# Wide attention with one score pass, row-wise softmax and 128x128 transposes of the normalised weights

**Trace summary.** One profiled execution on the slowest core, in us unless ns is written; L12 is line 12 of the kernel. 1 busy time (PEld: TensorE's weight loads), 2 busy tenths in 40 slices (PEclk: granted clock), 3 DMA queues, 4 the chain that ended last, 5 costly groups with the idle time before them and its releaser, 6 DMA issues. The chain is left out here.

```text
span 2129.5 us, 41568 instructions
## 1 busy us (share of the span) xinstructions
PE 1559.2 (73%) x15933; PEld 913.5 (43%) x15933; DVE 1151.1 (54%) x2306; ACT 888.5 (42%) x1518; POOL 635.2 (30%) x520
## 2 busy tenths in 40 slices
PE   3683584499999722969899588548888888989726
PEld 1452354133333422944456255313444444444525
DVE  2573584588887135549542457335555555555144
ACT  1351362177777421311354235223545455555304
POOL 2011113000000052727444000112455445545215
PEclk8896796599999855979999779756999999999857
DMA  8523312322120070210000000031121212211202
GB/s 219 135 74 84 90 55 67 80 42 38 36 39 15 1 264 0 79 32 0 1 1 2 0 2 2 21 109 33 43 54 32 53 32 51 52 32 25 79 11 58
DMA packets 118170, 108.87 MB, mean 51 GB/s; under 512 B 21888, under 2 KB 100904, under 8 KB 117224
## 3 DMA queue, kind: packets, MB, share of 16 engines
q1 hardware_dynamic: 115560, 101.43, 18.2%
q0 software_dynamic: 2432, 4.99, 0.9%
HBM read 58.64 MB, written 27.99 MB: 41 GB/s over the span
## 5 line engine op out<-in xcount | busy, mean ns | idle before, releaser
L1806 DVE TENSOR_REDUCE ta_mxp<-ps 128x1 f32<-128x401 f32 x512 | 264.3, 569 | 264.7 <-PE ps L1721 261.9
L2225 DVE TENSOR_REDUCE ac_mxp<-ps 128x2 f32<-128x802 f32 x256 | 239.7, 986 | 63.0 <-PE ps L2148 61.2
L2251 ACT ACTIVATE w<-ps 128x512 f32<-128x512 f32 (+1 forms) x416 | 215.1, 604 | 89.6 <-PE ps L2164 76.7
L1829 ACT ACTIVATE ta_prob<-ps 128x2048 f32<-128x2048 f32 (+1 forms) x112 | 196.5, 1755 | 120.6 <-PE ps L1761 120.6
L2148 PE MATMUL ps<-kflat,ac_qb 48*128 48x401 bf16 x512 | 111.6, 360 | 52.4 <-DMA kflat<-kd 27.5
L1757 PE MATMUL ps<-qxf,ta_k 32*128 32x256 f32 (+1 forms) x1664 | 133.6, 405 | 12.8 <-ACT ta_shiftT L1847 9.2
L1721 PE MATMUL ps<-ta_kb,ta_qb 96*128 96x401 bf16 x512 | 130.4, 355 | 13.4 <-DMA ta_kb<-ta_kh 12.7
L1893 POOL TENSOR_TENSOR yT<-ta_prob 128x1024 f32<-128x1024 f32 x40 | 94.0, 2351 | 138.5 <-ACT ta_prob L1829 117.4
L2164 PE MATMUL ps<-ac_qb,kflat 50*128 50x256 bf16 x768 | 123.7, 280 | 12.2 <-ACT w L2251 4.9
L1893 POOL TENSOR_TENSOR z<-ta_prob 128x1024 f32<-128x1024 f32 x40 | 94.1, 2353 | 107.1 <-ACT ta_prob L1829 87.4
L2184 PE MATMUL ps<-w,vflat 128*32 128x256 f32 (+1 forms) x1664 | 121.0, 408 | 0.5 <-ACT w L2251 0.5
(11 more groups left out here) (367 smaller groups left out, 3479.3 us busy)
## 6 DMA issues: line engine op xcount, KB each, us to landing
ta_kb<-ta_kh SPq DMA_DIRECT2D x128, 100.1 KB
ta_kb<-ta_kl SPq DMA_DIRECT2D x64, 100.1 KB
kflat<-kd SPq DMA_DIRECT2D x32, 150.1 KB
v<-p_vt SPq DMA_DIRECT2D x16, 256.0 KB, 3.2
a_vs<-v SPq DMA_DIRECT2D x32, 128.0 KB, 2.7
e_wi<-in_e_in SPq DMA_DIRECT2D x1, 4096.0 KB, 13.4
e_wd<-in_e_down SPq DMA_DIRECT2D x2, 2048.0 KB, 16.0
kd<-c_part SPq DMA_DIRECT2D x36, 100.0 KB, 2.3
```

The lines of the kernel that those rows point to most:

```text
L1806: v.tensor_reduce(mxp[:, qt * G + g, c:c + 1], k.ps[:, turns.bank(slot), 0:401], AX.X, ALU.max).then_inc(scores_read.s, 1)
L1829: a.activation(prob[0:rows, n % 3, :, 0:w], k.ps[0:rows, 2:6, 0:w], ACT.Exp, scale=scale).then_inc(exp_done.s, 1)
L2225: v.tensor_reduce(mxp[:, :, j // 4, j % 4], k.ps[:, 2 * (m % 2):2 * (m % 2) + 2, 0:401], AX.X, ALU.max).then_inc(scores_read.s, 1)
L2251: a.activation(prob[0:rows, slot(s, u), :], k.ps[0:rows, 4 + n % 3, :], ACT.Exp, scale=scale).then_inc(exp_done.s, 1)
```

**Starting point.**

| What | Value |
|---|---|
| Time, median of 3 runs (lowest to highest) | 2134.96 us (2133.04 to 2138.66) |
| The profiled execution's own time | 2131.44 us |
| Its span in the profile | 2129.5 us |
| Granted TensorE clock, mean of the span | 0.854 |
| Busy over the span: PE / DVE / ACT / POOL | 1559.2 / 1151.1 / 888.5 / 635.2 us |
| Row maxima of the stage (L1221, VectorE) | 64 instructions, 686 ns each, started between 1026.2 and 1150.9 us |
| Stretch 1022 to 1165 us (the stage), PE / DVE / ACT / POOL busy | 135.35 / 53.03 / 73.79 / 66.69 us of 143.00, granted clock 0.96 |

**Reference program.**

```python
def _L1_attn_ref(x, w_qkv, w_fproj, b_fproj, w_out, b_out):
    ...
    scale = DIM_HEAD ** (-0.5)
    ...
    q = q * cos + rotate_half(q) * sin + fenc
    k = k * cos + rotate_half(k) * sin + fenc
    dots = jnp.einsum('bhid,bhjd->bhij', q, k) * scale
    attn = jax.nn.softmax(dots, axis=-1)
    out = jnp.einsum('bhij,bhjd->bhid', attn, v)
    out = out.transpose(0, 2, 1, 3).reshape(b, n, INNER)
    return out @ w_out.T + b_out
```

**Modification.**

`stage_wide` is replaced by `stage_turned`, again with 32 steps of two heads (here `rows = 64`, `mask = None`, so PG = 1 and NS = NP = 32). The scores are made once, queries on the partitions, into two alternating pairs of PSUM banks. ScalarE takes the exponential in four pieces of 128x256, each with its row's negated maximum as the bias and with the row sums from the accumulator (`accum_out`). VectorE inverts the sums, GpSimd multiplies each 128x256 piece of the exponentials by its column of inverses in place, TensorE transposes the eight 128x128 blocks of the two heads, and ScalarE (head 0) and VectorE (head 1) copy 128x512 each from PSUM to SBUF for the value matmul. VectorE copies the result out. The layout for this case and the core of the new function:

```diff
-                stage_wide(nc, k, "a2", 64 ** -0.5, q2, k2, v2, sub(w1, W1, "q"), o2)
+                stage_turned(nc, k, "a2", 64, 64, 64 ** -0.5, None, q2, k2,
+                             lambda b, t, j, g: v2[:, 2 * b + t, j * P + g * 64:j * P + (g + 1) * 64], o2, w1)
...
+    RP, RT = 4, 6
+    by_act = [u for u in range(2 * NP) if (u % 4 == 0 if mask == "causal" else u % 2 == 0 and mask is None)]
+    by_vec = [u for u in range(2 * NP) if u not in by_act]
...
+                def plain_scores(i):
+                    if i > 1:
+                        pe.wait_ge(exped.s, exped.at(i - 1))
...
+                    for qt, c, n in lay["q"]:
+                        for h in range(2):
+                            b, j, g, r = head(2 * i + h)
+                            qs = q[r:r + D, j, b * N + qt * P:b * N + (qt + 1) * P]
+                            bank = k.ps[:, 2 * (i % 2) + h, :]
+                            ins = pe.matmul(bank[:, c:c + n * P], qs, kk[r:r + D, j, b * N:b * N + n * P],
+                                            start=(mask != "causal"), stop=True, skip_group_check=True)
+                    ins.then_inc(scores.s, 1)
+
+                def turn(i):
+                    pe.wait_ge(scaled.s, scaled.at(i + 1))
+                    for h in range(2):
+                        u = 2 * i + h
+                        if u > 2:
+                            pe.wait_ge(*mover(u - 3))
+                        for qt, t, c in lay["turned"]:
+                            c0 = at_q[qt][0] + t * P
+                            ins = pe.transpose(k.ps[:, 4 + u % 3, c:c + P], prob[:, i % RP, h, c0:c0 + P], k.ident[:, :])
+                        ins.then_inc(turned.s, 1)
+
+                def weigh(i):
...
+                    for n, (t, c, w, o) in enumerate(lay["weigh"]):
                         for h in range(2):
+                            b, j, g, r = head(2 * i + h)
+                            ins = pe.matmul(k.ps[r:r + rows, 7, o:o + w], val(b, t, j, g),
+                                            pt[:, (2 * i + h) % RT, c:c + w], start=(n == 0), stop=(n == 1),
+                                            skip_group_check=True)
+                    ins.then_inc(weighed.s, 1)
+
+                for i in range(NP + 4):
+                    if i < NP:
+                        plain_scores(i)
+                    if 0 <= i - 3 < NP:
+                        turn(i - 3)
+                    if 0 <= i - 4 < NP:
+                        weigh(i - 4)
...
+                for i in range(NP + 5):            # VectorE
+                    if i < NP:
+                        maxima(i)
+                    for u in (2 * i - 6, 2 * i - 5):
+                        if u in by_vec:
+                            move(u)
+                    if 0 <= i - 1 < NP:
+                        invert(i - 1)
+                    if 0 <= i - 5 < NP and (i - 5) % PG == PG - 1 and mask != "after":
+                        store((i - 5) // PG)
...
+                def exponent(i):                   # ScalarE
+                    a.wait_ge(negmax.s, negmax.at(i + 1))
...
+                    for h in range(2):
+                        for qt, c, n in lay["q"]:
+                            ins = a.activation(prob[:, i % RP, h, c:c + n * P], k.ps[:, 2 * (i % 2) + h, c:c + n * P], ACT.Exp,
+                                               bias=negm[:, i % 2, h, qt:qt + 1], scale=scale,
+                                               accum_out=sums[:, i % 2, h, qt:qt + 1])
+                    ins.then_inc(exped.s, 1)
...
+                for i in range(NP + 5):
...
+                    for u in (2 * i - 6, 2 * i - 5):
+                        if u in by_act:
+                            move(u)
+                    if i < NP:
+                        exponent(i)
...
+                for i in range(NP):                # GpSimd
+                    g_.wait_ge(inverted.s, inverted.at(i + 1))
+                    for h in range(2):
+                        for qt, c, n in lay["q"]:
+                            o = prob[:, i % RP, h, c:c + n * P]
+                            ins = g_.tensor_scalar(o, o, inv[:, i % 2, h, qt:qt + 1], None, ALU.mult)
+                    ins.then_inc(scaled.s, 1)
```

More of the change, by code:

```diff
@@ L1109, in stage_project_rotary, with blocks_of, stage_turned, head @@
     act.passed(len(vunits))
[L1112 to L1119, removed]
+def blocks_of(mask):
+    if mask is None:
+        return dict(cols=512, q=((0, 0, 2), (1, 256, 2)), turned=((0, 0, 0), (1, 0, 128), (0, 1, 256), (1, 1, 384)),
+                    weigh=((0, 0, 512 // 2, 0), (1, 256, 256, 0)))
+    if mask == "causal":
+        return dict(cols=384, q=((1, 0, 2), (0, 256, 1)), turned=((0, 0, 0), (1, 0, 128), (1, 1, 256)),
+                    weigh=((0, 0, 256, 0), (1, 256, 128, 128)))
+    return dict(cols=512, q=((0, 0, 2), (1, 256, 2)), turned=((0, 1, 0), (1, 1, 128), (0, 0, 256)),
+                weigh=((1, 0, 256, 0), (0, 256, 128, 0)))
+def stage_turned(nc, k, name, rows, D, scale, mask, q, kk, val, out, home=None):
+    G = P // rows
+    PG = G // 2
+    NS = B * H // G
+    NP = NS * PG
+    RP, RT = 4, 6
+    lay = blocks_of(mask)
+    W = lay["cols"]
+    at_q = {qt: (c, n * P) for qt, c, n in lay["q"]}
+    TW = len(lay["turned"]) * P
+    by_act = [u for u in range(2 * NP) if (u % 4 == 0 if mask == "causal" else u % 2 == 0 and mask is None)]
+    by_vec = [u for u in range(2 * NP) if u not in by_act]
+    (scores, maxed, negmax, exped, inverted, scaled, turned, moved_a, moved_v, weighed, stored) = (k.sems[n] for n in (
+        "scores", "scores_read", "negmax", "exp_done", "inverted", "divided", "st_ready", "act", "vec", "probs_used",
+        "out_read"))
+    def head(u):
+        i, h = divmod(u, 2)
+        s, p = divmod(i, PG)
+        b, j = divmod(s, B * H // G // B)
+        g = 2 * p + h
+        return b, j, g, rows * g
+    def mover(u):
+        if u in by_act:
+            return moved_a.s, moved_a.at(by_act.index(u) + 1)
+        return moved_v.s, moved_v.at(by_vec.index(u) + 1)
     with ExitStack() as ctx:
@@ L1123, in sb @@
             return ctx.enter_context(nc.sbuf_tensor(name + "_" + n, shape, dtype))
[L1125 to L1138, removed]
-        with nc.Block() as block:
[L1141 to L1147, removed]
+        home = sb("prob", [P, RP * 2 * W]) if home is None else home
+        prob = home[:, 0:RP * 2 * W].rearrange("p (r h c) -> p r h c", r=RP, h=2)
+        pt = sb("pt", [P, RT, TW])
+        mx = sb("mx", [P, 2, 2, 2])
+        negm = sb("negm", [P, 2, 2, 2])
+        sums = sb("sums", [P, 2, 2, 2])
+        inv = sb("inv", [P, 2, 2, 2])
+        kept = sb("kept", [P, TW]) if mask == "after" else None
+        with nc.Block() as block:
             @block.scalar
@@ L1151, in _ @@
                 a.preload_act_table_set(EXP_LN)
+            if mask == "after":
+                @block.vector
+                def _(v):
+                    v.memset(kept[:, 0:P], 1.0)
+                    v.tensor_copy(kept[:, P:3 * P].rearrange("p (n c) -> p n c", n=2),
+                                  k.keep_kq[:, :].unsqueeze(1).broadcast_to([P, 2, P]))
         with nc.Block() as block:
@@ L1155, in _ @@
             def _(pe):
[L1156 to L1160, removed]
-                        for h in range(2):
[L1162 to L1170, removed]
-                        for h in range(2):
[L1172 to L1181, removed]
-                        for h in range(2):
[L1183 to L1214, removed]
+                def plain_scores(i):
+                    if i > 1:
+                        pe.wait_ge(exped.s, exped.at(i - 1))
+                    if mask == "causal":
+                        for h in range(2):
+                            pe.matmul(k.ps[:, 2 * (i % 2) + h, P:3 * P], k.identb[:, :],
+                                      k.mask_qk[:, :].unsqueeze(1).broadcast_to([P, 2, P]), start=True, stop=False,
+                                      skip_group_check=True)
+                    for qt, c, n in lay["q"]:
+                        for h in range(2):
+                            b, j, g, r = head(2 * i + h)
[4 more added lines that the diff above has]
+                    ins.then_inc(scores.s, 1)
@@ new lines, in weigh @@
+                def weigh(i):
+                    s, p = divmod(i, PG)
+                    if p == 0:
+                        pe.wait_ge(stored.s, stored.at(s))
+                    for h in range(2):
+                        pe.wait_ge(*mover(2 * i + h))
+                    for n, (t, c, w, o) in enumerate(lay["weigh"]):
+                        for h in range(2):
+                            b, j, g, r = head(2 * i + h)
+                            ins = pe.matmul(k.ps[r:r + rows, 7, o:o + w], val(b, t, j, g),
+                                            pt[:, (2 * i + h) % RT, c:c + w], start=(n == 0), stop=(n == 1),
```

(92 more changed lines are left out.)

**After the run.** New time over old: 1.009, so slower.

| | before | changed kernel |
|---|---|---|
| Time, median (lowest to highest) | 2136.18 us (2133.04 to 2138.66), 4 runs | 2155.85 us (2148.92 to 2160.36), 4 runs |
| Ratio of the times, 95% interval | | 1.009 (1.0055 to 1.0125) |
| Span of the profiled execution | 2129.5 us | 2146.8 us |
| From the stage's first score matmul to the first matmul of the next stage | 1024.17 to 1161.78, 137.6 us | 1024.08 to 1180.03, 156.0 us |
| One step, steady | 4.03 us | 4.67 us |

The loss lies in the stage that was changed: it is 18.3 us longer in the two traces, and the rest of the program takes 1991.9 and 1990.8 us.

What follows compares the result with a forecast made beforehand. TensorE was taken to bound the stage; a step of about 3.15 us would save 28 us over 32 steps, less 4 us at the ends, 24 to 27 us net: 2109 us, range 2096 to 2124 us.

Steps and rivals of the forecast that it cites:

- The step that failed: Changed stage: the other engines come close to TensorE's 2.95 us, so a step of about 3.15 us was expected.
- the longer chain from step to step: Changed stage: filling and draining the pipeline was to cost some 4 us more.
- Its sum: Whole kernel: 32 x 0.88 = 28 us less, 4 us lost at the ends, 24 to 27 us net.
- TensorE's own work: Changed stage, per step: scores 1.06, value matmuls 0.92 and eight transposes 0.97, about 2.95 us.
- The transposes' price: Eight transposes on TensorE: 1.94 us at what was taken as the low clock, halved to 0.97 us.
- ScalarE and VectorE: Changed stage, work per step: ScalarE 2.5 to 3.3 us in all, VectorE about 2.5 us.
- GpSimd's price: Changed stage, per step: four products of 128x256 at the tensor-by-tensor price of 0.725 us, 2.9 us.
- The strongest way to the other side: GpSimd's per-partition-scalar product costs over 1 us, sets a 4.3 us step, TensorE's clock falls: 2148 us; slower had chance 0.05.
- The chance of 0.05 for slower: Whole kernel: chance given to a time slower by over 0.3%, against 0.91 for faster by over 0.3%.

**Why the prediction was wrong.**

The kernel was forecast to fall from 2135 to 2109 us (2096 to 2124) and rose to 2155.85 us, 0.9% above the kernel before.

**The main cause, shown.** Each of the stage's 32 steps takes 4.67 us instead of 4.03 us because of a ring of waits between TensorE and VectorE. The value matmuls wait until VectorE has copied the result before out of the one PSUM bank for results. That copy stands last in VectorE's turn (its pass through the loop), behind the maxima of scores that TensorE makes only after the last value matmuls. With the copy alone moved to the head of the turn the step fell to 3.60 us and the kernel took 2130.1 us, faster than before the change (ratio 0.9963, 0.9943 to 0.9983). With the copy moved only up to behind the maxima the step was 4.29 us and the kernel took 2142.6 us.

**The step that failed.** The prediction added up each engine's work in a step and took the step to be that of the busiest engine plus a little, 3.15 us. It gave the longer chain from step to step only 4 us for filling and draining, once. It never followed the waits around a turn. They could be read in the change: the order of VectorE's turn, one bank for results, and value matmuls one step behind the copy. By the starts in the trace of the changed kernel the links of this ring fill the whole step, 4.68 us, with TensorE waiting 1.50 us a step for the copy and VectorE 2.25 us for the scores.

The Trainium skill (Perfetto Trace Analysis, Matmuls) advises rotating independent matmul groups through different PSUM banks, so that copying one result out overlaps the next group's matmuls. The trace agrees in so far as the one bank for results makes TensorE wait 1.50 us a step; moving the copy removed that wait with the one bank kept, and a second bank was not tried.

**Its sum.** A step of 3.15 us gives 28 us less over 32 steps, and with 4 us lost at the ends 24 us net, so 2111 us; the forecast of 2109 us took off 26 us without a reason. The loss at the ends did not show. Beyond 32 steady steps the stage took 8.6 us before (137.6 - 32 x 4.03), 6.6 us in the changed kernel (156.0 - 32 x 4.67), and 8.9 us with the ring open (the copy at the head of VectorE's turn) and GpSimd multiplying tensor by tensor (108.1 - 32 x 3.10).

**TensorE's own work: right in kind, 0.15 us too low.** It was put at 2.95 us a step, for the scores, eight transposes and the value matmuls. With the ring open and half of GpSimd's products left out the step was 3.10 us with TensorE busy throughout, made up of 1.06 us of scores, 1.03 us of transposes (forecast 0.97) and 1.01 us of value matmuls (forecast 0.92). The transposes' price was halved from a row of 1.94 us, assumed to be at the low clock; the granted clock there was 0.50, the 1.2 GHz level, so that was right. The kernel with half of the products left out took 2100.1 us. With the ring open and nothing left out, GpSimd multiplying tensor by tensor, the kernel took 2107.2 us. That this is close to the 2109 us forecast says little for the forecast: it is another kernel, with two further edits.

**ScalarE and VectorE: right.** They were put at 2.5 to 3.3 us and about 2.5 us; in the changed kernel they are busy for 2.53 and 2.39 us of a step.

**GpSimd's price: too low.** Its product of 128x256 was priced at 0.725 us by a product of two full tensors, 2.9 us a step. With a per-partition scalar it took 0.927 us, 3.63 us a step, as the four records overlap a little. That is the second limit, hidden behind the ring: 3.60 us a step once the ring was open, in which GpSimd was busy all the time.

**The strongest way to the other side: the side was right, the mechanism was not.** It let GpSimd set a step of 4.3 us at over 1 us for a product, and TensorE's gaps lower its clock, for 2148 us. The time came out 8 us from that, by luck. But GpSimd sat idle for 1.04 us of every step, with half of its products left out the step stayed at 4.67 us (2153.5 us), and the granted clock stayed at 1.00, the 2.4 GHz level, over the ten steps with TensorE busy for 31.71 of 46.74 us. The chance of 0.05 for slower covered one dear instruction and no ring.

**What to carry to other kernels.**

When a change gives a pipelined loop a new order, adding each engine's work gives only a lower bound for the step. For each buffer with a single copy, write down who frees it, where that stands in its engine's turn, and what that engine waits for ahead of it; if this leads back to the engine that wants the buffer, the durations along the way are a second bound. After a run, a step longer than every engine's work is the sign of a ring, and two engines that each wait long for the other say where; put the instruction that frees a buffer at the head of the turn before buying buffers or faster instructions.

**What the runs showed of the hardware that was not expected.**

- A product of 128x256 in float32 on GpSimd takes 0.927 us with a per-partition scalar and 0.612 us as tensor by tensor with the scalar's column repeated; with two full tensors and a third as the output it took 0.725 us in the kernel before. The Trainium skill (GPSIMD Engine Reference, Engine selection) calls elementwise work with one input roughly line-rate and two-input work about twice as slow as on VectorE; for this product the one-input form was the dearer, and the measurement decides.
- VectorE's negation of 128x4 from SBUF to SBUF takes 0.17 us in the changed kernel, where GpSimd is idle at that moment, and 0.46 us with the copy of the result moved behind the maxima, where GpSimd is multiplying. With tensor-by-tensor products one negation began at 1099.45 us and took 0.65 us, beside a product that began at 1099.46 us and took 0.61 us: it ended about as the product did. A step later one began at 1102.55 us, 0.03 us ahead of a product, and took 0.17 us. The Trainium skill (SBUF — State Buffer, Who interferes with whom) says that a VectorE instruction in a 2-port mode and a GpSimd instruction hold one pair of ports exclusively, so that the later fully blocks. The first negation's end and the second's short time agree, if the product got the ports first in the one case and the negation in the other; starts 0.01 and 0.03 us apart cannot show the order. Beside the per-partition scalar form the picture is less clear: with GpSimd busy in it for all of a 50 us stretch, the stage's 32 negations took 0.17 to 0.89 us, with a median of 0.22 us. No run here tried the negation in another form, so the cause stays argued.
- The eight transposes of 128x128 in float32 cost TensorE 1.03 us at a granted clock of 1.00. The four reads of the accumulator are instructions of 0.205 us each, but the next exponential begins 0.09 us after a read begins, so four exponentials of 128x256 with their sums take 1.93 us.
